# A four-layer conditioned sequence kernel: third weight block and its products moved ahead of the mask, GpSimd's block copies issued without a wait between them, and a new order of the steps on every engine

### What does this kernel compute?

```python
x = _L0_cond_ref(x, cond_1024, cond_1024)         # top-64 mask of the 128 channels per sequence, scaled
x = _L1_cond_ref(x, cond_1024, ...)               # c6 = silu(c) @ Wc; 16-head attention, gelu MLP, both modulated and gated
x = _L2_cond_ref(x, cond_1024, mask, ...)         # two graph attentions (16 heads, 20 keys) on self_feat, with edge bias
x = _L3_cond_ref(x, cond_1024, ...)               # film(rmsnorm(x)), 1-head attention, film(rmsnorm(x)), gelu MLP
```

```python
# layer 3
ss = cond @ w + b                                  # film1, film2: scale and shift
V = h @ v_w + v_b; out = attn @ V; x = x_in + (out @ proj_w + proj_b)
# layer 2
vcq = concat([x, where(x.sum(-1) == 0, 0, q)]); self_feat = vcq @ W_self.T + b_self
# layers 1 and 2
out = softmax(q k) @ v                             # three attentions with 16 heads of 8 features
```

### Which lines change?

It has four parts. SP issues w3 ahead of `cst` and the rest of w1. PE makes film products and two of the three products of "last" in the prologue, between four `keep_clock` and six new ones that write to a quarter of chunk 3; the third product, for `qself`, stays in the list and has semaphores of its own. GpSimd waits once behind the four copies of a block instead of behind each. And `TURNS` has another order of the chunks for all four engines. The numbers of steps are the same.

```diff
-SHARED = {"pe": [("last", 0), ("films", 0)],
+SHARED = {"pe": [("last", 0)],
...
-    "pool": "s02s1s3000 231s110332 132201231s 0100111s10 2010212230 0233133130 2322233013 0232102013 23",
+    "pool": "s10s320011 01013s2222 0313s32s00 0s00030022 2211221122 0303313121 0213313321 3331021312 30",
...
             sp.dma_start(w1s[:, 0:W1AT["wq"]], w1[:, 0:W1AT["wq"]]).then_inc(ld_wc, 16)
+            sp.dma_start(w3s[:, :], w3).then_inc(ld_w3, 16)
             sp.dma_start(cst[:, :], consts).then_inc(ld_const, 16)
             sp.dma_start(w1s[:, W1AT["wq"]:W1N], w1[:, W1AT["wq"]:W1N]).then_inc(ld_w1, 16)
-            sp.dma_start(w3s[:, :], w3).then_inc(ld_w3, 16)
...
                         expand_values(pool, int(name[-1]), c, i, r).then_inc(vb_pool[c], 1)
-                        pool.wait_ge(vb_pool[c], copies[c])
+                    pool.wait_ge(vb_pool[c], copies[c])
...
                     act.activation(wvp[:, :], a_lo[2][:, 0:D], ACT.Copy)
-                    act.activation(qself[:, :], a_lo[2][0:B, D:2 * D], ACT.Copy)
-                    act.activation(bvp[:, :], a_hi[2][:, 0:D], ACT.Copy).then_inc(l3w_act, 1)
+                    act.activation(bvp[:, :], a_lo[2][:, D:2 * D], ACT.Copy).then_inc(l3w_act, 1)
                 elif name == "films":
                     act.wait_ge(films_mm, 1)
+                    act.wait_ge(qself_mm, 1)
+                    act.activation(qself[:, :], a_hi[3][0:B, 0:D], ACT.Copy).then_inc(qself_in, 1)
...
                 elif name == "qself":
-                    dve.wait_ge(l3w_act, 1)
+                    dve.wait_ge(qself_in, 1)
...
             pe.wait_ge(spin_set, 1)
-            keep_clock(a_lo[3], 2)
+            keep_clock(a_lo[3], 3)
...
             last.then_inc(mods_mm, 1)
-            keep_clock(a_lo[3], 7)
+            keep_clock(a_lo[3], 4)
+
+            pe.wait_ge(ld_w3, 16)
+            for k in range(4):
+                last = pe.matmul(a_lo[3][:, B * k:B * (k + 1)], w3of(("film1", "film2")[k // 2], k % 2),
+                                 condc[:, :], start=True, stop=True)
+            last.then_inc(films_mm, 1)
+            pe.wait_ge(ld_cols, 16)
+            pe.matmul(a_lo[2][:, 0:D], w3of("wvT"), w3of("wp"), start=True, stop=True)
+            pe.matmul(a_lo[2][:, D:2 * D], colof("bv3").to_broadcast([P, P]), w3of("wp"),
+                      start=True, stop=True).then_inc(l3w_mm, 1)
+            keep_clock(b_lo[3], 6)
...
                 elif name == "last":
-                    pe.wait_ge(ld_cols, 16)
                     pe.wait_ge(ld_w2, 16)
-                    pe.wait_ge(ld_w3, 16)
-                    pe.matmul(a_lo[2][:, 0:D], w3of("wvT"), w3of("wp"), start=True, stop=True)
-                    pe.matmul(a_lo[2][0:B, D:2 * D], condc[:, :], w2of("wsq"), start=True, stop=True)
-                    pe.matmul(a_hi[2][:, 0:D], colof("bv3").to_broadcast([P, P]), w3of("wp"),
-                              start=True, stop=True).then_inc(l3w_mm, 1)
-                elif name == "films":
-                    pe.wait_ge(ld_w3, 16)
-                    for k in range(4):
-                        last = pe.matmul(a_lo[3][:, B * k:B * (k + 1)], w3of(("film1", "film2")[k // 2], k % 2),
-                                         condc[:, :], start=True, stop=True)
-                    last.then_inc(films_mm, 1)
+                    pe.matmul(a_hi[3][0:B, 0:D], condc[:, :], w2of("wsq"), start=True, stop=True)\
+                        .then_inc(qself_mm, 1)
```

More of the change, by code:

```diff
@@ L248, in build @@
          inverse, bqs_done, mcol_done, part_done, band_set, zeroed, selTb_done, l3w_act, spin_set, lnr_done,
-         films_mm, films_done, ld_wc) = (sem(n) for n in (
+         films_mm, films_done, ld_wc, qself_mm, qself_in) = (sem(n) for n in (
              "const_set", "score_mm", "score_in", "clip_set", "ln_done", "keys_done", "dve_step",
@@ L253, in build @@
              "mcol_done", "part_done", "band_set", "zeroed", "selTb_done", "l3w_act", "spin_set", "lnr_done",
-             "films_mm", "films_done", "ld_wc"))
+             "films_mm", "films_done", "ld_wc", "qself_mm", "qself_in"))
         (turned, qkv_mm, logits, pt_mm, pv_mm, up_mm, down_mm, one_mm,
```

### Where does the old version spend its time?

The page is one execution under the profiler, slowest core; times in us unless marked ns, Lnnn a source line. Parts: engine busy times, 40 slices in busy tenths (PEclk is TensorE's granted clock), DMA queues, the critical chain, the costliest instruction groups (busy, mean ns, idle before and its releaser), DMA issues.

```text
span 165.4 us, 5514 instructions
## 1 busy us (share of the span) xinstructions
PE 132.2 (80%) x2182; PEld 107.0 (65%) x2182; DVE 127.5 (77%) x439; ACT 94.2 (57%) x206; POOL 77.9 (47%) x260
## 2 busy tenths in 40 slices
PE   6992979876578889899998999726777558988893
PEld 3873778755566677688877767615655437668792
DVE  0486989999579999998387299918699999899801
ACT  3690059999398927677999749711353222273160
POOL 2192350487774110023788788888882410305500
PEclk9998555999699999999999999985589996899999
DMA  5999100000000000000000000000000000000102
GB/s 144 315 409 354 46 0 4 2 6 4 0 4 4 0 0 4 2 0 0 0 4 6 0 8 4 4 0 6 2 8 0 2 4 0 0 2 4 50 13 63
DMA packets 4634, 6.11 MB, mean 37 GB/s; under 512 B 704, under 2 KB 3936, under 8 KB 4480
## 3 DMA queue, kind: packets, MB, share of 16 engines
q1 hardware_dynamic: 3872, 5.47, 9.5%
q10 hardware_dynamic: 736, 0.30, 0.7%
HBM read 5.24 MB, written 0.52 MB: 35 GB/s over the span
## 4 chain that ended last, share of the span: by engine, by line
DVE 31%; POOL 31%; PE 23%; issue 11%; DMA 2%; POOLq 1%; ACT 0%; DVEq 0%; ACTq 0%
POOL vb L289 26%; PE bank L882 3%; POOL rstd L369 2%; PE bank L1002 2%; DVE xn L666 2%; PE bank L1025 2%; DVE st L643 2%; PE bank L1015 2%; DVE xm L681 2%; PE bank L962 2%; PE bank L875 2%; DVE xres L764 2%; DVE xn L663 2%; DMA xin<-in_x 2%; DVE xm L685 2%
## 5 line engine op out<-in xcount | busy, mean ns | idle before, releaser
L289 POOL COPY vb<-vS 32x64 f32<-32x64 f32 x192 | 48.7, 254 | 22.6 <-DVE vS L690 10.9
L369 POOL TENSOR_TENSOR rstd<-var,half 128x2 f32<-128x2 f32 x16 | 11.9, 744 | 39.2 <-DVE var L651 20.3
L473 ACT ACTIVATE kx<-bank,kbias,cst 128x160 f32<-128x160 f32 (+1 forms) x48 | 21.7, 562 | 0.0
L493 ACT ACTIVATE pr<-bank,col 128x256 f32<-128x256 f32 x32 | 13.8, 484 | 10.2 <-PE bank L1002 10.2
L487 ACT ACTIVATE kx<-bank 128x512 f32<-128x512 f32 x24 | 13.5, 598 | 8.8 <-PE bank L975 8.8
L962 PE MATMUL bank<-kx,qT 32*32 32x80 f32 (+1 forms) x768 | 13.6, 263 | 5.5 <-ACT kx L473 2.3
L992 PE MATMUL bank<-vb,kx 128*32 128x36 f32 x768 | 11.4, 211 | 7.8 <-POOL vb L289 6.5
L992 PEld LDWEIGHTS bank<-vb,kx 128*32 128x32 f32 x768 | 9.3, 119 | 11.3 <-issue 10.8
L975 PE MATMUL bank<-cst,pr 128*128 128x128 f32 x96 | 15.5, 305 | 1.4 <-ACT pr L483 1.4
L483 ACT ACTIVATE pr<-pr 128x320 f32<-128x320 f32 (+1 forms) x24 | 11.6, 524 | 8.1 <-DVE pr L726 8.1
L463 ACT ACTIVATE qT<-bank,bqs 128x256 f32<-128x256 f32 x16 | 7.9, 497 | 14.0 <-PE bank L932 14.0
(11 more groups left out here) (168 smaller groups left out, 322.0 us busy)
## 6 DMA issues: line engine op xcount, KB each, us to landing
adjs<-in_adj SPq DMA_DIRECT2D x1, 1408.0 KB, 11.5
w3s<-in_w SPq DMA_DIRECT2D x1, 1024.0 KB, 9.0
w1s<-in_w SPq DMA_DIRECT2D x1, 768.0 KB, 7.0
w2s<-in_w SPq DMA_DIRECT2D x1, 512.0 KB, 9.8
out<-xres SPq DMA_DIRECT2D x4, 128.0 KB, 1.9
w1s<-in_w SPq DMA_DIRECT2D x1, 384.0 KB, 4.4
xin<-in_x ACTq DMA_DIRECT2D x2, 128.0 KB, 3.3
xin<-in_x SPq DMA_DIRECT2D x2, 128.0 KB, 3.0
```

The source lines that it names most:

```text
L289: return eng.tensor_copy(vb[buf(a)][c][S * r:S * r + S, :, b4, :, DH * r:DH * r + DH], src[:, :, :, DH * r:DH * r + DH])
L369: pool.tensor_tensor(rstd[c][:, :], var[c][:, :], half[:, :], ALU.pow).then_inc(rstd_done[c], 1)
L473: last = act.activation(kx[i][c][:, :, r, 0:kn], b_hi[c][:, 0:CB * kn].rearrange("p (b k) -> p b k", k=kn), ACT.Identity, bias=kbias[:, a, ...
L493: act.activation(hid[c][:, i, :], quarter[(i + 2) % 4][c], ACT.Gelu, bias=colof(name, i)).then_inc(gelu_done[c], 1)
```

### How long did it take before?

| | |
|---|---|
| median of 3 runs | 166.19 us (165.47 to 166.62) |
| profiled execution | 167.13 us |
| its span in the profile | 165.4 us |
| mean granted TensorE clock | 0.907 of full |
| busy: PE, DVE, ACT, POOL | 132.2, 127.5, 94.2, 77.9 us |
| instructions | 5514 |

### What happened to the run time?

The edit saved 3.6% of the run time.

| | before | changed |
|---|---|---|
| median (least to most) | 166.13 us (165.47 to 166.62) | 159.93 us (159.33 to 161.20), 4 runs |
| ratio, 95% interval | 1 | 0.9639 [0.9572, 0.9706] |
| profiled execution, span | 167.13, 165.4 us | 159.94, 158.2 us |
| mean granted TensorE clock | 0.907 | 0.935 |

The changed kernel is 3.6% faster. The forecast was 155.0 us, so about half of the forecast gain of 11 us came. The ratios leave out slow runs, those over 1.5% above the fastest of the same kernel, and the medians keep them, so the two can differ, most in e9.

A forecast was written before the change was run, and what follows sets the result against it. GpSimd's copies pace 31 to 51 and 76.6 to 122.3 us, DVE and PE the stretch between. Sum: 167.1 - 3 (start) - 2.3 - 6.2 = 155.6, median 154.7; second way 155.5; said 155.0 us, range 149.5 to 162.5.

The forecast's parts named there:

- the copies' period: GpSimd's value copies without a wait would repeat each 0.175 us, saving 16.8 us of POOL's time over 48 blocks.
- rival A: GpSimd's copies gain little: 160 us with copies 0.269 apart, 163 with no gain at all; chance 0.14.
- Terms 2 and 4: The stretches paced by copies, 31 to 51 and 76.6 to 122.3 us, shorten by 2.3 and 6.2 us.
- a sign of being right: PE's L992 would no longer wait for the copies to vb; such waits were 6.5 us in four waits.
- rival B: The new fixed lists fit badly and engines wait at heads of lists: 159 us, up to 163; chance 0.18.
- Term 1: The prologue: products moved ahead of the mask and edge steps behind vS bring the first values near 27, -3 us.
- The clock: With no idle stretch ahead of the mask, PE's clock stays at its upper level through 16 to 29 us.
- The tail: The 43 us after 122.3 us hold the same work behind the last values, so a change of 0.
- The second way: Check by DVE's work: from near 27.3 us at 91% busy it takes 84.3 us; 156.4, as a median 155.5 us.
- C: Rival: slower, chunk 3's copies on POOL held back behind rstd1 norms of chunks 0 and 1; 171 us, chance 0.06.
- hold-up of copies by DVE: Time GpSimd's copies last longer because of DVE beside them, 4.2 us over 192 copies, left as it is.

The follow-up runs named there:

- e9: The changed kernel with three more keep-clock matmuls behind the mask, where PE idled; 160.82 us, 0.9600 of the kernel before.
- G: Group of six GpSimd copies in e1, in the kernel's own form, source and target as in the kernel; copies 0.288 us apart.
- e1: The changed kernel with nine groups of six GpSimd copies added in the prologue as a probe; only the copies' spacing is read, 0.178 to 0.288 us.
- e2: The changed kernel with the wait behind every single copy again; 160.15 us, 0.9648 of the kernel before.
- e7: The kernel before with the fourth copy of every block left out, waits kept; 158.07 us, 0.9518 of the kernel before.
- e4: The kernel before with only the new order on all four engines, old start and old waits; 165.17 us, 0.9966 of the kernel before.
- e5: The changed kernel with the fourth copy of every block left out; 158.83 us, 0.9534 of the kernel before.
- e10: The changed kernel with copies of the second and third attention issued in turn, so every second keeps its partitions; 163.89 us, 0.9860 of the kernel before.
- e3: The kernel before with only the new start, old order and old waits kept; 166.49 us, 1.006 of the kernel before.
- e11: The changed kernel with old order and waits, but DVE's three edge steps moved behind the first values; 164.33 us, 0.9887 of the kernel before.
- e12: As e11, with the fourth copy of every block left out as well; 157.82 us, 0.9483 of the kernel before.
- E against B: Two groups of six 32-partition copies in e1, partitions kept: in E each copy signals, in B only the last; both took 1.12 us.
- e8: The changed kernel without the six new keep-clock matmuls ahead of the mask; 161.17 us, 0.9688 of the kernel before.

### Where the prediction was right and where it was wrong, point by point

**The time.** 159.93 us lies inside the stated range of 149.5 to 162.5, and the direction was right, but the two terms that should have brought three quarters of the gain did not come as forecast. That the time is not at 163 is owed to the new order together with the new start, which no term of the sum carried. Measured against the mechanism that the prediction gave, this is luck.

**The step that failed: the copies' period.** The prediction took 0.175 us for a copy without a wait, from the flag copies, as "the nearest row in kind". Those copies write to the same 128 partitions each time; the copies of a block write to four groups of 32 in turn. The other row, four memsets to four different groups, 0.129 apart and with a gap, was nearest in the property that decides, and it gave 0.269, near the 0.288 of G. Shown by e1: the same copy is 0.178 apart with the partitions kept and 0.27 to 0.29 with them moved. So the 16.8 us of POOL's time became 144 x 0.004, 0.6 us, and no measurable gain (e2), which is the "no gain at all" end of rival A, 163 us. The prediction also set the flag rows against what the Trainium skill (VectorE: DVE Perf Modes, section The DRAIN you can't avoid) reports of chained vector copies, the same time with and without a semaphore each. The kernel's time came out as by that rule (e2), though only because its partitions move; where they stay the copies do overlap.

**Terms 2 and 4, -8.5 us.** Their size was about right for the pace that they assumed (e7, -8.0). Their mechanism did not take place: the stretch with the copies is as long as before. What did take place in it is that DVE does 7.8 us more work in the same time, and PE waits for copies 0.7 us instead of 6.5. The prediction named that last as a sign of being right; it came from the order, since no such wait stands in the profiles of e2 and e4 either, which have the new order and the old waits. The prediction gave the order no gain of its own; rival B gave it only a loss.

**Term 1, -3 us.** In the two profiles the first values came 4.5 us earlier, not 3. These are single executions: other profiles with the new start and order have the first values at 26.0 (e5, e9) to 27.0 (e10), and e7, with the old ones, at 29.1. So the start became 2.1 to 4.5 us shorter, around the 3 of the term. Its parts held well: w3 landed at 10.7 (said: 11.1), the mask began at 15.5 (15.8), it took 2.3 us (1.9), and qT was at 24.91 (25). But this is no term that can be taken alone. With the old order the start gives nothing (e3, +1.0) or 1.9 us with the edge steps moved (e11), and the order without the start 0.6 (e4), while both give 5.8 (e2). So what was wrong with the term is not its size but that it could be added by itself. The prediction had put the edge steps into this term, rightly, but took the rest of the order as a frame in which the start simply shifts everything.

**The clock.** The upper level held through the mask as forecast, but not to 29: it fell near 20, after PE had idled from 18.06 to 19.82 behind the mask, and was 0.52 in 20 to 27. The forecast counted idle time ahead of the mask only. No cost of it could be measured (e9).

**The tail, 0.** Behind the last `y` it is as long as before, 35.6 us in both, as forecast. But the stretch just ahead of it, from the last copy on, went from 8.4 to 5.9 us, which the prediction had nowhere. Before, PE was done with the last products of "values" (L992) at 126.6, and DVE came to their last `y` only at 129.6, since other work stood ahead of it; now the two stand at 121.9 and 122.3. In these two profiles the order's gain came out there.

**The second way.** It took DVE at 91% from the first values to the last; measured 88% (85.5 of 96.8 us to the last `y`), and 89% in 31 to 122.3 even with a quarter of the copies gone (e5). With 0.88 for 0.91 the prediction's 84.3 us are 87.2, and 155.5 becomes 158.4, where e5 to e7 and e12 lie. So the forecast would probably have been some 3 us low even with copies at 0.175; the bound behind the copies was nearer than it said. That this bound is DVE in the lists' order, and not DVE's work alone, is argued from its 98% in 31 to 51 and 88% over the whole stretch; no run took DVE's work away.

**The rivals.** A: its premise holds to the full, its 163 us does not, as the start and the order together give 3 us more than term 1 had. That 159.93 falls on A's other number, 160, is chance: this was worked out from copies 0.269 apart, and with 0.288 the same sum gives 162.6. B did not happen. C did not either: of the inverse roots around chunk 3's blocks the first two waited 1.25 and 2.23 us, and the long wait came behind all of the blocks, as POOL's timeline shows,

```profile
51.31 1.11 POOL L289 COPY vb<-vS 32x64 f32<-32x64 f32 x4
60.52 0.76 POOL L369 TENSOR_TENSOR rstd<-var,half 128x2 f32<-128x2 f32 x1 [8.10 <-DVE var L652]
```

where the next copies had no values before 65.2. What the prediction called hold-up of copies by DVE rose a little, from 4.2 us to 50.3 - 192 x 0.231 = 5.9.

What stays open is how much of the order's share is due to which move; only the edge steps were moved alone.

### What carries over to other kernels?

Before pricing back-to-back instructions from a row, match the row in what may decide, here which partitions source and target have from one instruction to the next, not in the name of the operation; a probe of six copies each way settles it. A new order of work and an earlier start can be worth little each and much together, so look which engines each of them frees ahead of the first step that needs all. Where a stretch is bound by one engine, read how full the next one gets in it (here DVE, 98% as soon as the copies let go) before counting the whole saving.

### What did the hardware show that was not expected?

Six copies of GpSimd are 0.178 us apart if source and target partitions stay and 0.270 to 0.288 if either moves, and a signal from each costs nothing by itself (E against B, both 1.12 us).

The part of w1 that PE needs first landed 5.4 us after its issue in the changed kernel and 4.4 in the kernel before. That is no sign that w3 behind it delays it: in the other profiles it took 4.5 to 6.3 us with w3 moved up, and 4.9 and 5.1 without (e4, e7). Where it came late, as in e3 and e8, PE waited up to 1.6 us for it and ran at the lower clock behind the wait.
